# Selective-scan stages: GpSimd takes the other half of the sum y in the middle stage, and u*B with dA held in PSUM in the last stage

**Profiler page.** The page is one execution under the profiler, slowest core; times in us unless marked ns, Lnnn a source line. Parts: engine busy times, 40 slices in busy tenths (PEclk is TensorE's granted clock), DMA queues, the critical chain, the costliest instruction groups (busy, mean ns, idle before and its releaser), DMA issues.

```text
span 457.4 us, 3800 instructions; the slowest of 8 cores (452.2 to 457.4 us)
## 1 busy us (share of the span) xinstructions
PE 341.4 (75%) x1131; PEld 190.2 (42%) x1131; DVE 373.5 (82%) x551; ACT 217.4 (48%) x402; POOL 140.6 (31%) x116
## 2 busy tenths in 40 slices
PE   0885999959979869769897798442578376776776
PEld 0654666636547445435454343121232122332324
DVE  2496355875066687998999999998987999999997
ACT  1364767736528679555656656120065322222220
POOL 2035111774203014464132132523409222222221
PEclk9997999988989989997999998875599699889889
DMA  8800000000000000714233173310046632334200
GB/s 215 284 1 3 23 0 1 0 0 2 0 1 2 0 0 13 173 36 70 86 89 82 60 103 82 92 46 0 0 98 163 161 115 92 92 92 94 46 1 23
DMA packets 14660, 27.87 MB, mean 61 GB/s; under 512 B 1824, under 2 KB 3168, under 8 KB 14256
## 3 DMA queue, kind: packets, MB, share of 16 engines
q1 hardware_dynamic: 13584, 26.96, 23.0%
q10 hardware_dynamic: 1056, 0.67, 0.5%
HBM read 26.94 MB, written 0.69 MB: 60 GB/s over the span
## 4 chain that ended last, share of the span: by engine, by line
DVE 56%; PE 27%; issue 8%; ACT 5%; DMA 2%; POOL 1%; DVEq 0%; SPq 0%; ACTq 0%
DVE hst L1678 17%; DVE hst L1689 7%; PE bank L1119 7%; PE bank L1042 4%; DVE dBx L1685 4%; DVE m_g L1635 3%; PE bank L1034 3%; PE bank L1036 2%; PE bank L1035 2%; DVE xs L1670 2%; DVE neg_max L1488 2%; DMA VO<-in_attn_o 2%; PE bank L1081 2%; DVE m_s L1649 1%; DVE hst L1542 1%
## 5 line engine op out<-in xcount | busy, mean ns | idle before, releaser
L665 POOL TENSOR_TENSOR xs<-xs,hst 128x512 f32<-128x512 f32 x32 | 41.7, 1302 | 158.5 <-DVE hst L1689 158.5
L1678 DVE TENSOR_TENSOR_SCAN hst<-dA,dBx 128x1024 f32<-128x1024 f32 x32 | 80.1, 2503 | 0.0
L1119 PE MATMUL bank<-PT,VO 128*128 128x512 f32 x128 | 67.3, 616 | 2.6 <-ACT PT L765 2.6
L1488 DVE TENSOR_REDUCE neg_max<-bank 128x1 f32<-128x512 f32 x64 | 43.7, 684 | 24.6 <-PE bank L1036 23.9
L813 ACT ACTIVATE Pb<-bank,neg_max 128x512 f32<-128x512 f32 x64 | 44.1, 690 | 32.9 <-DVE neg_max L1488 32.6
L1042 PE MATMUL bank<-ident,Pb 128*128 128x128 f32 x256 | 41.1, 286 | 17.4 <-DVE GT_lo L1454 16.8
L653 POOL TENSOR_TENSOR Pb<-Pb,rsum 128x512 f32<-128x512 f32 x22 | 25.8, 1173 | 86.9 <-DVE rsum L1493 86.8
L1034 PE MATMUL bank<-xnT_hi,GT_hi 128*128 128x512 f32 x64 | 45.5, 711 | 4.2 <-ACT Pb L813 2.6
L1042 PEld LDWEIGHTS bank<-ident,Pb 128*128 128x128 f32 x256 | 33.3, 149 | 35.5 <-issue 29.1
L896 ACT ACTIVATE dA<-delta,A_c 128x1022 f32<-128x1022 f32 x32 | 36.5, 1141 | 22.1 <-DVE hst L1678 16.5
L765 ACT ACTIVATE PT<-bank 128x512 f32<-128x512 f32 x64 | 38.0, 595 | 10.1 <-PE bank L1042 9.8
(11 more groups left out here) (232 smaller groups left out, 690.3 us busy)
## 6 DMA issues: line engine op xcount, KB each, us to landing
BCs<-rows SPq DMA_DIRECT2D x26, 512.0 KB, 4.8
Pb<-rows SPq DMA_DIRECT2D x6, 512.0 KB, 4.9
wB<-rows SPq DMA_DIRECT2D x8, 256.0 KB, 3.5
PT<-rows SPq DMA_DIRECT2D x8, 256.0 KB, 5.8
W1T<-in_W SPq DMA_DIRECT2D x1, 1024.0 KB, 10.7
W2T<-in_W SPq DMA_DIRECT2D x1, 1024.0 KB, 13.4
W3T<-in_W SPq DMA_DIRECT2D x1, 1024.0 KB, 15.5
VO<-in_attn_q SPq DMA_DIRECT2D x1, 576.0 KB, 6.4
```

The source lines that it names most:

```text
L665: pool.tensor_tensor(y[:, 1, :], y[:, 1, :], hst[:, k % 2, 1, :], ALU.add).then_inc(y_added.sem, 1)
L1119: ins = pe.matmul(YA[:], VO[:, m, h * P:(h + 1) * P], PT[:, h % 2, m, :], start=(h == 0 and m == 0), stop=(h == NH - 1 and m == NT - 1))
L1488: dve.tensor_reduce(neg_max[:, s % 4:s % 4 + 1], lg_bank(f"s{s}", a)[:], AX.X, ALU.max, negate=True).then_inc(max_ready.sem, 1)
L1678: dve.tensor_tensor_scan(flat(hst[:, k % 2]), flat(dA[:, k % 2]), flat(dBx[:, k % 2]), 0.0, ALU.mult, ALU.add).then_inc(scan_done.sem, 1)
```

**Old kernel.**

| what | value |
|---|---|
| median of 3 runs | 460.12 us (459.15 to 668.68) |
| the profiled execution, device time | 459.17 us |
| the profiled execution, span of its slowest core | 457.4 us |
| spans of the 8 cores | 452.2 to 457.4 us |
| granted TensorE clock, by core | 0.902 to 0.913 |
| busy share PE, DVE, ACT, POOL | 75%, 82%, 48%, 31% |

**Task.**

```python
A = -jnp.exp(A_log)
dA = jnp.exp(delta[..., None] * A)
dBx = delta[..., None] * Bm[:, :, None, :] * xs[..., None]
def step(h, inp):
    dA_t, dBx_t, C_t = inp
    h = dA_t * h + dBx_t
    y_t = jnp.einsum('bdn,bn->bd', h, C_t)
    return (h, y_t)
...
y = jnp.moveaxis(ys, 0, 1) + xs * D
y = y * jax.nn.silu(z)
out = jnp.einsum('bse,de->bsd', y, out_w)
```

**Change tried.** In the middle stage VectorE's add of half 0 is dropped, and GpSimd's add after each state covers both halves. In the last stage dA lies in two adjoining PSUM banks, with a single buffer, so that the exponential of state k waits for scan k-1; the banks of other tiles are exchanged for it. u*B of states 1 to 15 moves from VectorE to GpSimd there, which issues it after its add of half 1; u*B of state k waits for scan k-2. The core of the diff:

```diff
-        bank = [ctx.enter_context(nc.psum_tensor(f"bank{i}", [P, 512], F32)) for i in range(8)]
-
-        LG = bank[0:2]
-        TP = [bank[2], bank[7]]
-        YA = bank[3]
-        YB = bank[4]
-        H1, H2 = bank[5:7]
+        def psum(name, banks=1):
+            return ctx.enter_context(nc.psum_tensor(name, [P, banks * 512], F32))
+
+        LG = [psum("bank0"), psum("bank1")]
+        TP = [psum("bank2")]
+        pair = psum("bank34", 2).rearrange("p (m t) -> p m t", m=2)
+        YB, H2 = psum("bank5"), psum("bank6")
+        TP.append(psum("bank7"))
+        YA, H1 = pair[:, 0, :], pair[:, 1, :]
...
+        def dA_of(k, b):
+            return pair if b == LAST else dA[:, k % 2]
...
# GpSimd
             def add_y(k, b):
...
-                pool.tensor_tensor(y[:, 1, :], y[:, 1, :], hst[:, k % 2, 1, :], ALU.add).then_inc(y_added.sem, 1)
+                m = 1 if b == LAST else 0
+                pool.tensor_tensor(y[:, m:NHALF], y[:, m:NHALF], hst[:, k % 2, m:NHALF], ALU.add).then_inc(y_added.sem, 1)
+
+
+            def times_B(k, b):
+                if k == 1:
+                    pool.wait_ge(dBx_ready.sem, dBx_ready.now(b, 1))
+                else:
+                    pool.wait_ge(scan_done.sem, scan_done.now(b, k - 1))
+                bufs = bc_bufs(b)
+                pool.wait_ge(bc_loaded[b][k % bufs], 16 * (k // bufs + 1))
+                pool.tensor_tensor(dBx[:, k % 2], u[:], bc_of(k, b)[:, 0:1, :].broadcast_to([P, NHALF, S]),
+                                   ALU.mult).then_inc(dBx_ready.sem, 1)
...
                         if n >= 1:
                             add_y(n - 1, b)
+                        if n + 1 < NS and b == LAST:
+                            times_B(n + 1, b)
...
# ScalarE, s1
-                    if k >= 2:
+                    if b == LAST:
+                        if k == 0:
+                            act.wait_ge(decay_zeroed, 1)
+                        else:
+                            act.wait_ge(scan_done.sem, scan_done.now(b, k))
+                    elif k >= 2:
                         act.wait_ge(scan_done.sem, scan_done.now(b, k - 1))
-                    act.activation(dA[:, k % 2, :, 1:S], delta[:, :, 1:S], ACT.Exp, scale=A_c[:, k:k + 1]).then_inc(dA_ready.sem, 1)
+                    act.activation(dA_of(k, b)[:, :, 1:S], delta[:, :, 1:S], ACT.Exp, scale=A_c[:, k:k + 1]).then_inc(dA_ready.sem, 1)
...
# VectorE, after u
-                    if b < LAST:
+                    if b == LAST:
+                        dve.wait_ge(h1_free.sem, h1_free.now(b, h1_at(b, "xp")))
+                        dve.memset(pair[:, :, 0:1], 0.0).then_inc(decay_zeroed, 1)
+                    else:
...
# VectorE, s2
-                if n >= 2 and b < LAST:
-
-                    k = n - 2
-                    dve.wait_ge(hC_ready.sem, hC_ready.now(b, k + 1))
-                    if k:
-                        dve.wait_ge(y_summed.sem, y_summed.now(b, k))
-                    else:
-                        dve.wait_ge(skip_ready.sem, skip_ready.now(b, 1))
-                    dve.tensor_tensor(y[:, 0, :], y[:, 0, :], hst[:, k % 2, 0, :], ALU.add).then_inc(y_summed.sem, 1)
                 if 1 <= n <= NS:
...
                         dve.wait_ge(y_added.sem, y_added.now(b, k - 1))
-                        dve.wait_ge(y_summed.sem, y_summed.now(b, k - 1))
-                    dve.tensor_tensor_scan(flat(hst[:, k % 2]), flat(dA[:, k % 2]), flat(dBx[:, k % 2]), 0.0, ALU.mult,
+                        if b == LAST:
+                            dve.wait_ge(y_summed, k - 1)
+                    dve.tensor_tensor_scan(flat(hst[:, k % 2]), flat(dA_of(k, b)), flat(dBx[:, k % 2]), 0.0, ALU.mult,
                                            ALU.add).then_inc(scan_done.sem, 1)
-                if n < NS:
+                if n < NS and (b < LAST or n == 0):
```

More of the change, by code:

```diff
@@ L72 @@
 DIRECT = 2
-TAIL = ("w2", "w1", "w1", "xn2T", "s2_16", "zn", "gates", "g_copy", "s2_17", "b_epi0", "si", "znT",
+TAIL = ("w2", "w1", "w1", "xn2T", "s2_16", "zn", "gates", "g_copy", "b_epi0", "si", "znT",
         "si", "g_first", "b_epi1", "xmT", "xi", "mg", "g_second", "gexp", "xpad", "w1", "sres", "weights", "w_rows", "taps_1",
@@ L159, in unit_part @@
             return [(part, j) for j in islice(of_unit[part], 1)]
-        REST = {"s2_16": ("s2_before", NS), "s2_17": ("s2_before", NS + 1)}
+        REST = {"s2_16": ("s2_before", NS)}
         for p in TAIL:
@@ L357, in program @@
         vln_ready = Sem("vln_ready", 1)
+        decay_zeroed = plain("decay_zeroed")
         delta_ready = Sem("delta_ready", NHALF)
@@ L371, in program @@
         dve_x = Sem("dve_x", 3)
-        y_summed = Sem("y_summed", NS)
+        y_summed = plain("y_summed")
         experts_turned, experts_added, out_product = plain("experts_turned"), plain("experts_added"), plain("out_product")
@@ L489, in program @@
         sum_of = lambda b: x1 if b == LAST else sres
-        E_tail, O_tail = H1, (*LG, *TP)
+        E_tail, O_tail = YB, (*LG, *TP)
         OUT_PARTS = 2
@@ L501, in program @@
         N_ST_ATT = 4
-        ST = lambda n: bank[3 + n] if n < N_ST_ATT else YB
+        ST = lambda n: (YA, H1, YB, H2)[n] if n < N_ST_ATT else YB
         block = ctx.enter_context(nc.Block())
@@ L664, in add_y @@
                     pool.wait_ge(y_added.sem, y_added.now(b, k))
-                pool.tensor_tensor(y[:, 1, :], y[:, 1, :], hst[:, k % 2, 1, :], ALU.add).then_inc(y_added.sem, 1)
+                m = 1 if b == LAST else 0
[9 more added lines that the diff above has]
+                                   ALU.mult).then_inc(dBx_ready.sem, 1)
             def gate_y(b):
                 pool.wait_ge(y_added.sem, y_added.now(b, NS))
-                pool.wait_ge(y_summed.sem, y_summed.now(b, NS))
                 pool.tensor_tensor(flat(yz), flat(y), flat(sz), ALU.mult).then_inc(yz_ready.sem, 1)
@@ L845, in b_pro @@
                         act.wait_ge(y_added.sem, y_added.before(b))
-                        act.wait_ge(y_summed.sem, y_summed.before(b))
                     for m, (free, xi) in enumerate(((h1_free, h1_at(b, "xi0")), (h2_free, h2["xi1"]))):
@@ L1239, in late_w3 @@
                 if j == MOVED:
-                    pe.wait_ge(ybT_ready.sem, ybT_ready.before(b))
+                    pe.wait_ge(out_ready.sem, out_ready.before(b))
                 pe.wait_ge(free, count)
@@ L1268, in y_half0 @@
                 pe.wait_ge(hC_ready.sem, hC_ready.now(b, k + 1))
-                pe.matmul(Y_tail[:], ident[:], hst[:, k % 2, 0, :], start=False, stop=(k == NS - 1)).then_inc(y_summed.sem, 1)
+                pe.matmul(Y_tail[:], ident[:], hst[:, k % 2, 0, :], start=False, stop=(k == NS - 1)).then_inc(y_summed, 1)
             def b_out_half(c, b):
@@ L1282, in b_experts @@
                 pe.wait_ge(ybT_ready.sem, ybT_ready.now(b, 1))
-                pe.wait_ge(h1_free.sem, h1_free.now(b, h1_at(b, "xp")))
                 for t in range(NT):
@@ L1298, in b_epi3 @@
                 for t in range(NT):
-                    ins = pe.transpose(YA[:, t * P:(t + 1) * P], ybT[:, t * P:(t + 1) * P], ident[:])
+                    ins = pe.transpose(E_tail[:, t * P:(t + 1) * P], ybT[:, t * P:(t + 1) * P], ident[:])
                 ins.then_inc(out_full.sem, 1)
@@ L1702, in b_epi3 @@
                 dve.wait_ge(sres_ready.sem, sres_ready.now(b, 1))
-                dve.tensor_tensor(xo.rearrange("p t d -> p (t d)"), YA[:], sres.rearrange("p t d -> p (t d)"),
+                dve.tensor_tensor(xo.rearrange("p t d -> p (t d)"), E_tail[:], sres.rearrange("p t d -> p (t d)"),
                                   ALU.add).then_inc(out_ready.sem, 1)
             def b_gate(b):
-                dve.wait_ge(y_summed.sem, y_summed.now(b, NS))
+                dve.wait_ge(y_summed, NS)
                 dve.tensor_tensor(yz[:, 0, :], Y_tail[:], sz[:, 0, :], ALU.mult).then_inc(yz_ready.sem, 1)
```

**Effect.** Run time went down by 2.6%.

| | before | after |
|---|---|---|
| median | 459.63 us (458.09 to 668.68, 4 runs) | 447.07 us (446.75 to 447.79, 4 runs) |
| ratio to before | | 0.9738, 95% interval 0.9717 to 0.9760 |
| profiled execution, device time | 459.17 us | 447.79 us |
| its slowest core, span | 457.4 us | 446.0 us |
| spans of the 8 cores | 452.2 to 457.4 us | 440.0 to 446.0 us |

The account below looks back on a forecast made before the run. VectorE was taken to bound both stages, with TensorE close behind in the middle one. 460 less 10 (middle stage) less 15 (last stage) plus 2 (contention) gave 437 us, range 429 to 449 us.

Parts of the forecast that it names:

- contention: Both stages: longer GpSimd operations beside the scans cost time, allowed at 2 us in all.
- The last stage: Last stage: 15 products of 1.197 us leave VectorE, 18.0 us, of which 15 us was counted as gain.
- stretches of low TensorE clock: Last stage: at reduced clock TensorE may be the longer engine and take back some of the 18.0 us.
- Room on GpSimd and for the exponential: Last stage: GpSimd needs about 3.6 us per state of about 4.6; the single-buffer exponential must fit between scans.
- The middle stage: Middle stage: 16 VectorE adds of 0.895 us go, 14.3 us, of which 10 us was counted as gain.
- each period has room: Middle stage: scan k waits only for the sum of k-2, so GpSimd's add of about 2.35 us fits.
- TensorE nearly becoming the limit: Middle stage: TensorE has 2.7 us slack in 20 against about 2.2 saved; waits on it eat some gain.
- The mean of 0.895 us: Middle stage: time of one dropped VectorE add per state, 16 adds making 14.3 us.
- The rival of the prediction: Both stages: GpSimd's long operations stretch VectorE's two-input operations and scans, giving back about 24 us; 456 us, within 2%, chance 0.10.

**Why the prediction was right in direction and too large in size.**

The forecast was 437 us, 10 us from the middle stage and 15 us from the last one, less 2 us for contention. The kernel takes 447.07 us (ratio 0.9738, interval 0.9717 to 0.9760): it is faster and within the stated range of 429 to 449, but near its upper end, with about 12 us of the 23 forecast.

**The last stage: the size held.** It was forecast at 15 us, 18.0 us of dropped u*B less something for stretches of low TensorE clock. From its first to its last scan it fell from 86.2 to 71.1 us, 15.1 us. That the size came out so well is luck in part, as the reason for the deduction was not the right one. In the kernel before, the slowest core had a granted clock of 0.88 over this stage and VectorE was busy for 86.20 of 86.20 us, so TensorE was not the longer one; after the change all eight cores take 71.0 to 71.1 us, with a clock from 0.93 (core 2) to 0.98 (core 6) over the stage. The 3 us went elsewhere. With dA in PSUM but u*B on VectorE the period of a state is 5.65 us, and the changed kernel's is 4.74 us. Of the 1.12 us that u*B takes there between its neighbours' starts, some 0.1 us comes back between scan and product by C, which now follow each other directly, and some 0.1 us as the product by C takes 1.31 us beside the end of u*B in place of 1.21. The scan gives 0.1 us a state: 2.28 us with dA in PSUM, and 2.38 with both inputs in SBUF, where it starts 0.23 us before the end of GpSimd's add and so is held for a moment too. From the timeline of before:

```profile
400.44 2.38 DVE L1678 TENSOR_TENSOR_SCAN hst<-dA,dBx 128x1024 f32<-128x1024 f32 x1
399.40 1.27 POOL L665 TENSOR_TENSOR xs<-xs,hst 128x512 f32<-128x512 f32 x1 [4.48 <-DVE hst L1689]
```

**Room on GpSimd and for the exponential: held.** Add and u*B were counted at 3.6 us per state and took 1.27 + 2.35; the exponential into one buffer takes 1.12 us and ends before the product by C does. The scans of the last stage have no idle time ahead of them.

**The middle stage: the step that failed.** It was forecast to keep 10 of the 14.3 us of the dropped adds, as "each period has room" for a longer GpSimd add, with TensorE nearly becoming the limit. It kept none: 120.6 us before, 122.0 us after. The term that was mis-sized is the contention, 2 us for both stages. In a stretch of 13 states of the middle stage the scan, dBx and product by C took 10.6 us more, against 11.6 us of adds that were gone. The forecast let scan and add overlap; they did not: a scan that began 0.44 us into a GpSimd add took 4.05 us instead of 2.28. Half a sum moved to GpSimd adds 1.08 us there (2.35 less 1.27) for the 0.69 us that it takes on VectorE when nothing holds it, and whatever of it meets a VectorE instruction with both inputs in SBUF is paid in full. The mean of 0.895 us that the forecast used already had held time in it: of the 16 adds, 11 took 0.68 or 0.69 us and five 1.35 to 1.40.

**Not foreseen: the gap between the stages.** It grew from 41.0 to 43.5 us. There the last add and the gating of y follow each other on GpSimd, and the four 128x128 products of the second normalization took 2.06 us before and 6.26 us after, until these and the add behind them on GpSimd were done (328.96 us by the lines below, 329.05 for the products). With the long adds left out of the middle stage the gap was 41.4 us, so they are what lengthened it. VectorE in the timeline of before and then in that of the changed kernel, and GpSimd in the latter:

```profile
322.49 2.06 DVE L1427 TENSOR_SCALAR m_th<-xn,mom_b,rstd_sb_b 128x128 f32<-128x128 f32 x4
```

```profile
322.79 6.26 DVE L1449 TENSOR_SCALAR m_th<-xn,mom_b,rstd_sb_b 128x128 f32<-128x128 f32 x4
```

```profile
322.95 2.38 POOL L672 TENSOR_TENSOR xs<-xs,hst 128x1024 f32<-128x1024 f32 x1 [0.54 <-DVE hst L1706]
325.40 2.34 POOL L688 TENSOR_TENSOR hst<-xs,sz 128x1024 f32<-128x1024 f32 x1
327.70 1.26 POOL L721 TENSOR_TENSOR x<-x,xn 128x512 f32<-128x512 f32 x1
```

These products have one tensor input, so not only instructions with two are held. The Trainium skill, page "SBUF — State Buffer", section "Who interferes with whom", counts `tensor_scalar` among those that can use both of VectorE's port pairs; the trace agrees, with 6.26 us for four instructions of a shape that took 1.12 us for four at 316.54 us of the same timeline.

**The main cause of the outcome.** An instruction of VectorE with both inputs in SBUF and one of GpSimd took turns, 4.05 us for a scan of 2.28; a scan with one input in PSUM ran beside GpSimd's product of 2.35 us in its bare 2.28. The last stage gained 15.1 us because dA went to PSUM together with u*B to GpSimd: with dA in SBUF and all else the same the kernel took 476.84 us, and with u*B back on VectorE and the last stage's dA still in PSUM 460.34 us. The middle stage gained nothing because there both inputs of the scan, of dBx and of the product by C are in SBUF: the middle stage's change alone made the kernel slower, ratio 1.0070 (1.0048 to 1.0091), the last stage's alone faster, 0.9679 (0.9631 to 0.9726). That TensorE held the middle stage back is refuted: with the GpSimd sum left out there, and VectorE's instructions the same, the stage went from 122.0 to 106.0 us and the kernel to 430.34 us, while TensorE was busy for up to 19.04 of 20 us.

**The rival of the prediction**, put at 456 us (460 less 10 and 15, with its own 24 us given back, is 459 us), was that GpSimd's long operations stretch the scan to 3.3 us in the last stage and cost 0.6 us per state in the middle. Its mechanism was the right one for the middle stage, where the change gave back about the 14.3 us that it had dropped; in the last stage the scan went to 2.28 us and not to 3.3, since the dA in PSUM spares it. The forecast had both stages share one small allowance, where the place of the operands separates them.

**What to carry to other kernels.**

Before moving work from VectorE to GpSimd, list what VectorE does in the same time and where its operands lie: here the instructions with both inputs in SBUF added to the GpSimd time, and those that read one from PSUM did not. A free pair of PSUM banks can be worth more as the place of one operand of a long VectorE instruction than as a buffer, if GpSimd then gets work that fits beside it. In a profile, a record of VectorE or GpSimd that is longer than the shortest of the same form can hold a wait, as all the long ones followed up here did: compare the minimum with the mean before taking a mean as the price of an instruction.

**What the runs showed of the hardware.**

- The hold between VectorE and GpSimd goes both ways, by order of start, and stands in the record as busy time, not as idle time: a scan of 2.28 us showed 4.05 us when it began 0.44 us into a GpSimd add, and u*B of 2.35 us on GpSimd 4.34 us when it began 0.18 us into a scan.
- With dA of the last stage in SBUF in place of PSUM, scan and u*B ran one after the other, and the 15 states took 100.1 us in place of 71.1: 1.93 us a state.
- A scan of 1024 columns takes 2.28 us with one input in PSUM beside a running GpSimd product, no longer than its shortest record with both in SBUF.
- The exponential wrote 1022 columns into two PSUM banks in 1.12 us, against 1.14 us into SBUF.
